# First group's scan: eight of 32 drive products on POOL, from rows copied out of a TensorE bank of their own

### What is the reference?

```python
def _mamba(x, in_w, conv_w, conv_b, xproj_w, dt_w, dt_b, Alog, Dskip, out_w):
    ...
    dt, Bm, Cm = jnp.split(dbc, [DT_RANK, DT_RANK + D_STATE], axis=-1)
    delta = jax.nn.softplus(jnp.einsum('blr,dr->bld', dt, dt_w) + dt_b)
    A = -jnp.exp(Alog)

    def step(h, inp):
        u_t, d_t, b_t, c_t = inp
        dA = jnp.exp(d_t[:, :, None] * A)
        h = dA * h + (d_t * u_t)[:, :, None] * b_t[:, None, :]
        y = jnp.einsum('bdn,bn->bd', h, c_t)
        return (h, y)
    ...
    y = ys.transpose(1, 0, 2) + xi * Dskip
    y = y * _silu(z)
```

### What was edited?

In the first group, steps 5, 8, 11, 14, 17, 20, 23 and 26 ("pooled") get their B row in a bank of its own (`OWNB`, bank 4), which TensorE writes two steps ahead, after the C row of step m - 2. ScalarE copies that row into one of two SBUF buffers (parts of `es_all`) ahead of the decay of step m - 1, POOL multiplies it by delta x u ahead of its product of step m - 2, and VectorE then issues only the scan in that step, with the drive read from SBUF. The other steps of the first group and all steps of the other groups work as before, with semaphores of their own for the first group.

```diff
--- before.py
+++ after.py
@@ -194,6 +194,7 @@
         ptc = [*(sb(f"ptc{r}", [P, T])[:, :] for r in range(2)), *qks[3:5]]
         ptc = [v.rearrange("p (a t) -> p a t", a=2) for v in ptc]
 
+        own_b = [es_all[:, r * T:(r + 1) * T] for r in range(2)]
         ab, rest = (state[0], state[1]), state[2:4]
         sqx, rsx = qks[6:8]
         sq1, rs1 = qks[4:6]
@@ -239,6 +240,28 @@
         z_kept = signal("z_kept", ["z1"])
         NM = 2 * NSTATE
         b_ready = signal("b_ready", list(range(NM)))
+        POOLED = tuple(range(5, 27, 3))
+        DRIVEN = [m for m in range(NM) if m not in POOLED]
+        first_b = signal("first_b_ready", DRIVEN)
+        first_drive = signal("first_drive_ready", DRIVEN)
+        own_row = signal("own_row", list(POOLED))
+        own_copy = signal("own_copy", list(POOLED))
+        own_drive = signal("own_drive", list(POOLED))
+
+        def is_first(i):
+
+            return isinstance(i, int) and i == 0
+
+        def is_pooled(i, m):
+
+            return is_first(i) and m in POOLED
+
+        def row_made(i, m):
+            return first_b(0, DRIVEN.index(m) + 1) if is_first(i) else b_ready(i - 1, m + 1)
+
+        def drive_made(i, m):
+            return first_drive(0, DRIVEN.index(m) + 1) if is_first(i) else drive_ready(i - 1, m + 1)
+
         bc_ready = signal("bc_ready", list(range(NM)))
         decay_ready = signal("decay_ready", list(range(NM)))
         c_ready = signal("c_ready", list(range(NM)))
@@ -284,7 +307,7 @@
         gated_ready = [signal(f"gated_ready{m}", list(range(NE))) for m in range(2)]
         down_done = [signal(f"down_done{m}", list(range(NC[m] // 2))) for m in range(2)]
 
-        BB, CBK, YSUM = (0, 1), 3, 2
+        BB, CBK, YSUM, OWNB = (0, 1), 3, 2, 4
 
 
         XB, VB, LB = (7, 5), (4, 6), (4, 5)
@@ -442,6 +465,11 @@
             def scan_outputs(i, paired):
 
                 for m in range(NM):
+                    if is_pooled(i, m + 2):
+                        own = own_b[POOLED.index(m + 2) % 2]
+                        pool.wait_ge(*own_copy(0, POOLED.index(m + 2) + 1))
+                        pool.wait_ge(*made_v(0, f"du{(m + 2) // NSTATE}"))
+                        pool.tensor_tensor(own, own, du[(m + 2) // NSTATE][:, :], ALU.mult).then_inc(own_drive.sem, 1)
                     pool.wait_ge(*state_ready(i, m + 1))
                     pool.wait_ge(*c_ready(i, m + 1))
                     if paired and m >= RING and not summed_at(m - RING):
@@ -605,6 +633,13 @@
                 afn(decay_of(m, led).rearrange("p (s t) -> p s t", s=GSEQ)[:, :, cut],
                     delta[d][:, :].rearrange("p (s t) -> p s t", s=GSEQ)[:, :, cut], ACT.Exp,
                     scale=a_neg[:, m:m + 1]).then_inc(decay_ready.sem, 1)
+
+            def own_row_kept(i, m):
+                n = POOLED.index(m)
+                act.wait_ge(*own_row(i, n + 1))
+                if n >= 2:
+                    act.wait_ge(*state_ready(i, POOLED[n - 2] + 1))
+                afn(own_b[n % 2], bank[OWNB][:, :], ACT.Copy).then_inc(own_copy.sem, 1)
 
             def c_row(i, m):
                 act.wait_ge(*bc_ready(i, m + 1))
@@ -693,6 +728,8 @@
 
                 for k in steps(before):
                     if i is not None and k + AHEAD < NM:
+                        if is_pooled(i, k + AHEAD + 1):
+                            own_row_kept(i, k + AHEAD + 1)
                         decays(i, k + AHEAD, before is not None)
                         c_row(i, k + AHEAD)
                     if before is not None and (i is None or k < T_AT[1] + 1):
@@ -933,11 +970,12 @@
                 dve.tensor_tensor(du[d][:, :], delta[d][:, :], u[d][:, :], ALU.mult).then_inc(prep_v.sem, 1)
 
             def driven(i, m):
-                dve.wait_ge(*b_ready(i, m + 1))
+                dve.wait_ge(*row_made(i, m))
                 if m % NSTATE == 0:
                     dve.wait_ge(*made_v(i, f"du{m // NSTATE}"))
                 b = bank[BB[m % 2]][:, :]
-                dve.tensor_tensor(b, b, du[m // NSTATE][:, :], ALU.mult).then_inc(drive_ready.sem, 1)
+                dve.tensor_tensor(b, b, du[m // NSTATE][:, :], ALU.mult)\
+                    .then_inc((first_drive if is_first(i) else drive_ready).sem, 1)
 
             def gated(i, d):
                 dve.wait_ge(*sum_done(i, NSTATE * (d + 1)))
@@ -946,14 +984,19 @@
                 dve.tensor_tensor(y[d][:, :], bank[YSUM][:, :], z[d][:, :], ALU.mult).then_inc(y_ready.sem, 1)
 
             def scan(i, m, led):
-                driven(i, m)
-                dve.wait_ge(*drive_ready(i, m + 1))
+                if is_pooled(i, m):
+                    driving = own_b[POOLED.index(m) % 2]
+                    dve.wait_ge(*own_drive(i, POOLED.index(m) + 1))
+                else:
+                    driving = bank[BB[m % 2]][:, :]
+                    driven(i, m)
+                    dve.wait_ge(*drive_made(i, m))
                 dve.wait_ge(*decay_ready(i, m + 1))
                 if m >= RING:
                     dve.wait_ge(*hc_ready(i, m + 1 - RING))
                 way = slice(None) if m < NSTATE else slice(None, None, -1)
                 dve.tensor_tensor_scan(state[m % RING][:, way], decay_of(m, led)[:, way],
-                                       bank[BB[m % 2]][:, way], 0.0, ALU.mult, ALU.add).then_inc(state_ready.sem, 1)
+                                       driving[:, way], 0.0, ALU.mult, ALU.add).then_inc(state_ready.sem, 1)
 
             def combine_fb(i):
                 dve.wait_ge(*comb_s(i, "rs"))
@@ -1308,16 +1351,24 @@
                     pe.wait_ge(*made_v(i, f"low{d}"))
                 if m == 0:
                     pe.wait_ge(*made_v(i, "delta1"))
-                if m >= 2:
-                    pe.wait_ge(*state_ready(i, m - 1))
-                mm(bank[BB[m % 2]][:, :], sel[:, n:n + 1].to_broadcast([P, P]), bc[d][:, :])\
-                    .then_inc(b_ready.sem, 1)
+                if not is_pooled(i, m):
+                    if m >= 2:
+                        pe.wait_ge(*state_ready(i, m - 1))
+                    mm(bank[BB[m % 2]][:, :], sel[:, n:n + 1].to_broadcast([P, P]), bc[d][:, :])\
+                        .then_inc((first_b if is_first(i) else b_ready).sem, 1)
                 if m:
                     pe.wait_ge(*c_ready(i, m))
                 else:
                     pe.wait_ge(*made_v(i, "rest1"))
                 mm(bank[CBK][:, :], sel[:, NSTATE + n:NSTATE + n + 1].to_broadcast([P, P]),
                    bc[d][:, :]).then_inc(bc_ready.sem, 1)
+                if is_pooled(i, m + 2):
+                    d, n = divmod(m + 2, NSTATE)
+                    if n < 2:
+                        pe.wait_ge(*made_v(i, f"low{d}"))
+                    if m + 2 > POOLED[0]:
+                        pe.wait_ge(*own_copy(i, POOLED.index(m + 2)))
+                    mm(bank[OWNB][:, :], sel[:, n:n + 1].to_broadcast([P, P]), bc[d][:, :]).then_inc(own_row.sem, 1)
 
             def summed(i, m, paired):
                 d, n = divmod(m, NSTATE)
```

### Where does the old version spend its time?

One profiled execution on the slowest core, in us unless ns is written; L12 is line 12 of the kernel. 1 busy time (PEld: TensorE's weight loads), 2 busy tenths in 40 slices (PEclk: granted clock), 3 DMA queues, 4 the chain that ended last, 5 costly groups with the idle time before them and its releaser, 6 DMA issues.

```text
span 671.3 us, 7543 instructions
## 1 busy us (share of the span) xinstructions
PE 571.4 (85%) x2114; PEld 220.1 (33%) x2114; DVE 463.6 (69%) x805; ACT 396.7 (59%) x697; POOL 270.1 (40%) x237
## 2 busy tenths in 40 slices
PE   7898778876969888989889799799898689989986
PEld 2444223331213243522232333322324235224551
DVE  4259999457788994778697957788898535440444
ACT  2854657555558986734587877445797353445532
POOL 0313565402578972135487750256598401000000
PEclk8976999975998999889996999999996897997899
DMA  7000000000001700000017000000072000003500
GB/s 299 0 1 0 0 1 0 0 0 1 0 0 66 249 1 1 0 1 0 8 48 247 18 0 0 0 0 0 9 252 62 0 1 0 1 8 136 177 1 8
DMA packets 11970, 26.86 MB, mean 40 GB/s; under 512 B 800, under 2 KB 8992, under 8 KB 11552
## 3 DMA queue, kind: packets, MB, share of 16 engines
q1 hardware_dynamic: 11936, 26.48, 11.7%
HBM read 13.40 MB, written 13.07 MB: 39 GB/s over the span
## 4 chain that ended last, share of the span: by engine, by line
PE 52%; DVE 20%; ACT 12%; issue 12%; POOL 2%; DMA 1%; DVEq 0%; ACTq 0%; SPq 0%; POOLq 0%
PE bank L1209 51%; DVE bank L940 4%; DVE state L955 3%; ACT qk L508 2%; ACT decay L508 2%; PE bank L1565 2%; ACT rs L508 2%; ACT es_all L508 1%; ACT hc L508 1%; POOL hc L451 1%; ACT c_sb L508 1%; ACT yg L508 1%; DVE qk L1052 1%; DVE xpad L888 1%; DVE es_all L1052 1%
## 5 line engine op out<-in xcount | busy, mean ns | idle before, releaser
L451 POOL TENSOR_TENSOR hc<-state,c_sb 128x512 f32<-128x512 f32 x128 | 162.1, 1270 | 141.8 <-DVE state L955 139.2
L955 DVE TENSOR_TENSOR_SCAN state<-decay,bank 128x512 f32<-128x512 f32 x110 | 134.3, 1221 | 5.3 <-ACT decay L508 0.8
L508 ACT ACTIVATE c_sb<-bank 128x512 f32<-128x512 f32 x128 | 76.3, 596 | 70.2 <-PE bank L1209 69.4
L1209 PE MATMUL bank<-bc,sel 128*128 128x512 bf16 x256 | 84.1, 409 | 28.0 <-DVE state L955 20.2
L940 DVE TENSOR_TENSOR bank<-bank,du 128x512 f32<-128x512 f32 x128 | 87.8, 686 | 7.9 <-PE bank L1209 5.4
L508 ACT ACTIVATE decay<-delta,a_neg 128x510 f32<-128x510 f32 x110 | 78.2, 716 | 2.9 <-DVE delta L928 2.9
L1209 PE MATMUL bank<-hc,packed 128*128 128x512 f32 x132 | 72.5, 634 | 6.3 <-POOL hc L455 3.1
L455 POOL TENSOR_TENSOR hc<-hc 128x512 f32<-128x512 f32 x48 | 60.9, 1269 | 3.8
L1209 PE MATMUL bank<-ps,w_f 64*128 64x512 f32 x192 | 59.3, 696 | 0.6 <-DVE ps L976 0.2
L1209 PEld LDWEIGHTS bank<-bc,sel 128*128 128x128 bf16 x256 | 20.5, 100 | 114.8 <-DVE state L955 56.5
L1052 DVE TENSOR_TENSOR qk<-qk,bank 128x1024 f32<-128x1024 f32 (+1 forms) x32 | 30.3, 950 | 26.3 <-ACT qk L508 16.5
(11 more groups left out here) (217 smaller groups left out, 900.2 us busy)
## 6 DMA issues: line engine op xcount, KB each, us to landing
skew<-es_all SPq DMA_DIRECT2D x16, 766.0 KB, 4.3
ps<-skew SPq DMA_DIRECT2D x16, 512.0 KB, 5.1
qk<-w_dram SPq DMA_DIRECT2D x1, 1536.0 KB, 14.4
packed<-w_dram SPq DMA_DIRECT2D x1, 1488.0 KB, 11.2
packed<-w_dram SPq DMA_DIRECT2D x1, 1245.5 KB, 8.4
out_dram<-fin SPq DMA_DIRECT2D x4, 128.0 KB, 2.3
packed<-w_dram SPq DMA_DIRECT2D x1, 325.5 KB, 3.1
drive<-idx_dram SPq DMA_DIRECT2D x1, 256.0 KB, 2.8
```

The source lines that it names most:

```text
L451: pool.tensor_tensor(hc[m % RING][:, :], state[m % RING][:, :], c_sb[m % RING][:, :], ALU.mult).then_inc(hc_ready.sem, 1)
L508: return act.activation(out_, in_, fn, **kw)
L955: dve.tensor_tensor_scan(state[m % RING][:, way], decay_of(m, led)[:, way], bank[BB[m % 2]][:, way], 0.0, ALU.mult, ALU.add).then_inc(stat ...
L1209: return pe.matmul(out_, lhsT, rhs, start=start, stop=stop)
```

### How fast was the old version?

| | before |
| --- | --- |
| median of 3 runs | 671.42 us (667.89 to 676.36) |
| the profiled execution | 673.12 us, span 671.3 us |
| TensorE (PE) busy | 571.4 us, 85% |
| VectorE (DVE) busy | 463.6 us, 69% |
| ScalarE (ACT) busy | 396.7 us, 59% |
| POOL busy | 270.1 us, 40% |

### What was predicted before the run?

The prediction took VectorE to set the pace of the first group's scan: 5.7 us saved by eight pooled steps, less 1.5 us for TensorE, gives 4.2 us, so 667.2 us, range 661.5 to 672.5.

### Faster or slower?

The kernel now needs 2.6% more time.

| | before | after |
| --- | --- | --- |
| median of 5 runs | 672.49 us (667.89 to 677.77) | 686.99 us (685.46 to 689.59) |
| ratio, after to before | | 1.0257, 95% interval 1.021 to 1.0304 |
| the profiled execution | 673.12 us, span 671.3 us | 689.59 us, span 687.8 us |
| first group's scan, first start to last end | 65.2 us (58.95 to 124.16) | 66.9 us (57.36 to 124.28) |
| mean granted clock of TensorE, share of full | 0.915 | 0.893 |

The kernel became 2.6% slower. Ratios here are taken from undisturbed runs alone, medians and ranges from all runs; where runs scatter widely the two differ.

What follows compares the result with a forecast made beforehand.

Steps and rivals of the forecast that it cites:

- the kernel's other three groups are as before: Groups two to four: claimed unchanged by the change, with no cost or gain put down for them.
- 0.71 us saved in each pooled step, 5.7 us in all: First group's scan: eight steps without VectorE's drive product last 1.14 us in place of 1.85; 5.7 us at most.
- The prices of the scan and of POOL's product: First group's scan, before the change: 1.22 us for a scan, 1.27 us for POOL's product.
- POOL's 5.08 us against VectorE's 4.84 us per three steps: First group's scan: POOL falls behind by about 0.25 us per three steps, which the ring of four states allows.
- setup that was counted on to let POOL catch up: VectorE's other work in the first group's scan: 2.8 us of setup, a gate and the next input.
- 1.5 us, all of it for TensorE: First group's scan, taken off the gain: 0.4 us each ahead of steps 4 and 20, 0.7 us for steps 22 to 27.
- VectorE sets the pace of the first scan: First group's scan: drive product and scan back to back, 1.85 us a step; POOL's product fits with 0.58 us idle.
- a pooled step with nothing in its way is 1.1 us long: First group's scan: from one scan's start to the end of its issue, put at 1.14 us.
- The TensorE work that closes the scan: End of the first group's scan: 11.75 us of TensorE work, starting at the release by a scan, moves forward with it.
- TensorE would take back part of the gain at the fifth step and behind the first direction's end: Ahead of steps 4 and 20, where TensorE ends VectorE's wait: 0.4 us taken off for each.
- The rival of the forecast: First group: scans wait 1.27 us each for POOL's in-order drives, about 676 us; slower by over 2% had chance 0.02.

### Why was the prediction wrong: it left out the loop, and it took the scan's price as fixed?

The forecast was 667.2 us, 4.2 us less than before, within 2%, with 661.5 to 672.5 as the range. The kernel took 686.99 us, 2.6% more than before.

**The step that failed first: "the kernel's other three groups are as before".** This is the main cause of the outcome. The forecast put nothing down for these groups. The first group got semaphores of its own for rows and drives, so the loop over the second and third group waits for row and drive by a value counted from i - 1, and for the decay by one counted from i. The decay's value then needs a register of its own, and the instruction that sets it stands between the drive product and the scan and holds the wait for the drive, so that it and the semaphore instruction behind it come after the drive. The traces show it as idle time of a scan behind its own engine's product: 9.3 us in 48 places, against 0.2 us in one before; a step of the second group's scan lasts 2.01 us in place of 1.84. Runs show it from both sides. With all of the change but no pooled step, the kernel took 688.87 us against 675.76 us before (medians; ratio 1.0091, 1.0021 to 1.016). With the pooled steps and the loop's old waits it took 671.68 us against the same 675.76 (ratio 0.9912, 0.9864 to 0.996). With the whole change and only the decay's wait moved ahead of the drive product in the loop, it took 672.99 us against 672.38 us before, ratio 0.9998 (0.9947 to 1.0049). The diff had the line that did it in full view, `b_ready(i - 1, m + 1)`; it was given no price.

**The idle time is not all of the loss.** By runs of a like granted clock, about 4 to 5 us of the 14.5 us between the medians go with the waits at the same clock, an estimate; the rest came with a lower clock. Of 16.5 us between the two profiled executions, 6.4 us came in the second group's stage, 10.2 us in the last stage, which has no scan; the others sum to about nothing. The third group's stage, with 4.4 us of the idle time, is only 0.8 us longer: there the idle time does not show in full. The last stage is TensorE's: the same 288 matmuls kept it busy 69.66 us at a granted clock of 0.75, against 59.30 us at 0.90 before. In the second group's stage the mean granted clock was 0.94 in place of 0.96: during its scan TensorE ran at the lower level from 224 to 227 and from 241 to 244 us, where the kernel before had its full clock at these times. In the profiled execution with the decay's wait moved, the last stage took 69.20 us at 0.83. There the second group's stage took 139.4 us (138.6 before, 145.0 after). So moving one wait gave back most of both parts, but how a wait in the loop leads to a low clock 200 us later was not shown and stays open.

**The step that failed second: 0.71 us saved in each pooled step, 5.7 us in all.** A pooled step is one whose drive product POOL makes. The first group's scan did not get shorter but 1.7 us longer (65.2 to 66.9 us), so the forecast gain would not have come without the loop's loss either. The prices of the scan and of POOL's product were taken from rows where the scan reads one operand from PSUM. A pooled scan reads both from SBUF, and then it and POOL (GpSimd) shut each other out: pooled scans took up to 2.24 us in place of 1.22, three POOL products 4.66 us in place of 3.81, and three steps 5.84 us. The forecast had weighed POOL's 5.08 us against VectorE's 4.84 us per three steps and found room; with the blocking POOL needed 5.84 us, more than the 5.55 us of the kernel before. The eight products did come off VectorE, 5.7 us; but the pooled scans were 3.3 us too long in all, setup that was counted on to let POOL catch up took 2.80 us in place of 1.64 beside POOL's products, waits for TensorE grew from 1.4 to 2.9 us, and one pooled scan waited 1.6 us for its decay. The forecast had taken off 1.5 us, all of it for TensorE. With the decay of six of the eight pooled steps put into PSUM (and the loop's old waits) the pooled scan took 1.20 us, three POOL products 3.73 us, and the first group's scan 62.9 us, 2.3 us less than before; the kernel took 664.93 us against 675.76 (ratio 0.9822, 0.974 to 0.9904), of which only the scan's 2.3 us are accounted for. The Trainium skill, "SBUF — State Buffer", section "SBUF: two separate sides", says that a VectorE operation with two SBUF inputs and a GpSimd operation that reads SBUF take one shared pair of ports as a lock, for the whole instruction, and that the loser waits. The trace agrees: a scan issued 0.11 us behind a POOL product lasted 2.24 us, where 1.20 us is its length without that.

**What held.** In the kernel before, VectorE sets the pace of the first scan, and a pooled step with nothing in its way is 1.1 us long (a scan at 66.55, the next product at 67.66 us). The TensorE work that closes the scan kept its 11.75 us and moved with the scan's end. That TensorE would take back part of the gain at the fifth step and behind the first direction's end was seen, at 0.4 us each. The sizes did not hold: the first of these waits shrank from 1.02 to 0.56 us, the second grew from 0.43 to 1.67 us, and a third of 0.66 us came at step 10.

**The rival of the forecast** was POOL being late by its order, 676 us. POOL did become the pace from step 11 to step 20 (no idle time from 78.82 to 102.2 us), with its own products made longer by the pooled scans, and not by its order alone; the first scan as a whole became 1.7 us longer.

### What carries over to other kernels?

When a change gives one pass of a loop its own semaphores, look at what that does to the wait values of the others: waits that shared one register may need two, and an instruction that sets a register between a product and what reads it, and takes over the wait for that product, delays every step of the loop, as here. Keep the counts equal, by raising the old semaphore to its full count in the special pass, or issue the wait with the new value ahead of the product. Before work is moved to POOL, count the SBUF operands of what VectorE runs beside it: leave one of the two in PSUM, or the engines take turns.

### What did the runs show of the hardware that was not expected?

- A register instruction between two dependent VectorE operations that holds the wait for the first, with a semaphore instruction behind it, cost 0.17 us a step (2.01 against 1.84 us), although it lasts 40 ns itself; with the register instruction alone the scan started 0.81 to 0.83 us after its drive in place of 0.70 to 0.74. Issued ahead of the first operation, the same instruction cost nothing that could be measured (ratio 0.9998, 0.9947 to 1.0049).
- A scan with both operands in SBUF is not slower by itself (1.20 us, the shortest of the eight, against 1.22 us), but it and POOL's products take turns: up to 2.24 us for the scan, and 4.66 us against 3.73 us for three products.
- TensorE's granted clock stayed at the lower of its two levels for 30 us with TensorE busy for 28.66 of them (620 to 650 us in the kernel after); before, in the same stage, it was low from 612 to 623 us and from 629 to 633 us.
